# GNN, linear attention and expert layer on one core: attention moved into the edge stage, later stages in chunks of seven tiles

## What was changed

- project keeps h and its scores alone. x streams through a ring of four chunks of seven tiles; normalising goes to ScalarE; the transposed normalised rows are stored (`turned`), and h with its score columns stays in `sums`, where it was written before to a buffer, and is stored to `node_rows` from there, with `gat_bias` added.
- q, k, v and the sums over k and v are made in attend_edges at pairs 4, 6, ... 198; the linear attention's output with its projection, and the residual sum (`mixed`), at 98 pairs spread from 214 to 475. The layer-normed x is stored as `residual`.
- The self loop scales the tile's own row of h in `sums` by its weight at the start of each of the first 98 pairs, so that `sums` is not zeroed first, and the edges add to it. The ring of `ps_tgt` is one bank instead of two, and `targets` come one group at a time.
- combine divides and adds the residual, join does the rest, both on seven tiles per VectorE instruction and chunk loads; GpSimd has no part in them any more.
- In the plan, the tables of pairs go through DRAM to lie on several partitions; one all-reduce and the zeroing of `big` are gone, and the order check of `dst` is made in project.

The diff, cut to its core:

```diff
+def project(nc, s, x, src_table, dst_row, dst, W, att_src, att_dst, gat_bias, w_norm1, w_qkv):
...
+                def columns(t):
+                    act.wait_ge(h_ready, t + 1)
+                    act.activation(s.sums[:, t, D:ROW], ps_h[:, t % 2, D:ROW], ACT.Copy, scale=h_scale[:, t:t + 1]).then_inc(cols_ready, 1)
+                    act.activation(s.scores[:, t, :].rearrange("p (a h) -> p a h", a=2),
+                                   ps_h[:, t % 2, D:WIDE].rearrange("p (a b) -> p a b", a=2)[:, :, 0:GH],
+                                   ACT.Copy, scale=h_scale[:, t:t + 1]).then_inc(cols_ready, 1)
...
+                in_turn([take_roots, normalise, copy_rT, columns], [0, 0, 2, 4], TILES)
...
+                        mm = pe.matmul(ps_h[:, t % 2, 0:WIDE], rT[:, t // CHUNK % 2, t % CHUNK, c * P:(c + 1) * P], w_ext[:, c, :],
+                                       start=(c == 0), stop=(c == C - 1))
+                    mm.then_inc(h_psum, 1)
+
+                in_turn([transpose_r, project_h], [0, 2], TILES)
...
-def attend_edges(nc, s, plan, out):
+KV_FIRST = 4
+KV_AT = {KV_FIRST + 2 * t: t for t in range(TILES)}
+KV_END = KV_FIRST + 2 * TILES
+MIX_FIRST = KV_END + 14
+MIX_AT = {MIX_FIRST + t * (PAIRS - 12 - MIX_FIRST) // TILES: t for t in range(TILES)}
+assert len(MIX_AT) == TILES
...
+                def own_row(n, j):
+
+                    if n < TILES:
+                        own = s.sums[:, n, 0:D].rearrange("p (h f) -> p h f", h=GH)
+                        v.tensor_tensor(own, own, self_w[:, n, :].unsqueeze(2).to_broadcast([P, GH, GF]), ALU.mult).then_inc(self_set, 1)
...
+                def elu(t):
+                    u = t % 2
+                    v.wait_ge(expd, t + 1)
+                    if t >= 2:
+                        v.wait_ge(acc_done, t - 1)
+                        v.wait_ge(q_stored[u], 16 * (t // 2))
+                    v.scalar_tensor_tensor(keys[:, u, :], ps_kv[:, 0:D], 0.0, exps[:, 0:D], ALU.max, ALU.add).then_inc(keys_ready, 1)
+                    v.scalar_tensor_tensor(q_out[:, u, :], ps_q[:, 0:D], 0.0, exps[:, D:2 * D], ALU.max, ALU.add).then_inc(q_ready, 1)
...
+                def divide(t):
+                    v.wait_ge(attended, t + 1)
+                    v.tensor_scalar(z[:, 0, :].rearrange("p (c j) -> p c j", c=C), att[:, :, P:P + 4], 1e-6, None, ALU.add).then_inc(z_step, 1)
...
+                    v.tensor_tensor(heads.rearrange("p (c j m) -> p c j m", c=C, j=4),
+                                    att[:, :, 0:P].rearrange("p c (j m) -> p c j m", j=4),
+                                    z[:, 1, :].rearrange("p (c j) -> p c j", c=C).unsqueeze(3).to_broadcast([P, C, 4, MF]),
+                                    ALU.mult).then_inc(heads_ready, 1)
+
+                def measure(t):
+                    v.wait_ge(hh_ready, t + 1)
+                    v.bn_stats(s.mix_stats[:, t, :], hh[:, t % 2, :]).then_inc(s.mix_stat, 1)
+
+                in_pairs([own_row, one_hot, fold, add_sum, score, leaky, weigh, look_up], [0, 1, 2, 6, 2, 2, 3, 0],
+                         [(KV_AT, 2, elu), (KV_AT, 6, keep_kv), (MIX_AT, 2, divide), (MIX_AT, 6, measure)])
...
+                def load_rT(t):
+                    c, i = t // CHUNK, t % CHUNK
+                    if t >= 2:
+                        act.wait_ge(kv_psum, t - 1)
+                    act.dma_start(rT[:, t % 2, :], s.turned[c * P:(c + 1) * P, i * D:(i + 1) * D]).then_inc(rT_in[t % 2], 16)
...
+                def exponents(t):
+                    u = t % 2
+                    act.wait_ge(kv_psum, t + 1)
+                    if t >= 1:
+                        act.wait_ge(q_ready, t)
+                    act.activation(exps[:, 0:D], ps_kv[:, 0:D], ACT.Relu, scale=-1.0).then_inc(bounded, 1)
+                    act.activation(exps[:, D:2 * D], ps_q[:, 0:D], ACT.Relu, scale=-1.0).then_inc(bounded, 1)
...
+                    if t >= 2:
+                        act.wait_ge(acc_done, t - 1)
+                    act.activation(values[:, u, :, 0:P], ps_kv[:, D:2 * D].rearrange("p (c n) -> p c n", c=C), ACT.Copy).then_inc(v_ready, 1)
...
+                    act.activation(exps, exps, ACT.Exp, scale=-1.0).then_inc(expd, 1)
...
+                def store_q(t):
+                    act.wait_ge(q_ready, t + 1)
+                    act.dma_start(s.queries[t * P:(t + 1) * P, :], q_out[:, t % 2, :]).then_inc(q_stored[t % 2], 16)
...
+                    act.dma_start(q_in[:, u, :], s.queries[t * P:(t + 1) * P, :]).then_inc(q_in_done[u], 16)
+                    rows_of = P if t < TILES - 1 else TAIL
+                    act.dma_start(x_row[0:rows_of, u, :], x[t * P:t * P + rows_of, :]).then_inc(x_in_done[u], 16)
...
+                    act.activation(xn[:, u, :], x_row[:, u, :], ACT.Identity, bias=s.ln_bias[:, t:t + 1],
+                                   scale=s.ln_scale[:, t:t + 1]).then_inc(xn_ready, 1)
...
+                    act.dma_start(s.residual[t * P:(t + 1) * P, :], xn[:, t % 2, :]).then_inc(xn_stored[t % 2], 16)
...
+                    act.activation(hh[:, t % 2, :], ps_out, ACT.Copy).then_inc(hh_ready, 1)
...
+                    act.dma_start(s.mixed[t * P:(t + 1) * P, :], hh[:, t % 2, :]).then_inc(mixed_stored[t % 2], 16)
...
+                in_pairs([bound, copy_hot, weights, store_blank], [1, 0, 1, 0],
+                         [(KV_AT, -3, load_rT), (KV_AT, 1, exponents), (KV_AT, 3, store_q),
+                          (MIX_AT, -3, load_mix), (MIX_AT, 0, normalise), (MIX_AT, 2, store_xn), (MIX_AT, 3, copy_headsT),
+                          (MIX_AT, 5, copy_hh), (MIX_AT, 6, store_hh)])
...
+                        pe.load(windows, plan.window[n // PAIR_RING:n // PAIR_RING + 1, j:j + 4])
                     w = pe.snap(windows[j % 4], min_val=0, max_val=WINDOWS - 1)
-                    from_item(pe, tgt_folded, n, 2, n - 1)
...
+                def kv_and_q(t):
+                    u = t % 2
+                    pe.wait_ge(rT_in[u], 16 * (t // 2 + 1))
+                    if t >= 1:
+                        pe.wait_ge(keys_ready, t)
+                        pe.wait_ge(q_ready, t)
+                        pe.wait_ge(v_ready, t)
+                    for c in range(C):
+                        pe.matmul(ps_kv[:, :], rT[:, u, c * P:(c + 1) * P], s.wq[:, c, D:3 * D], start=(c == 0), stop=(c == C - 1))
+                    for m in range(C):
+                        for c in range(C):
+                            mm = pe.matmul(ps_q[:, m * P:(m + 1) * P], s.wq[:, c, m * P:(m + 1) * P], rT[:, u, c * P:(c + 1) * P],
+                                           start=(c == 0), stop=(c == C - 1))
+                    mm.then_inc(kv_psum, 1)
...
+                    for m in range(C):
+                        mm = pe.matmul(acc[:, m, :], keys[:, u, m * P:(m + 1) * P], values[:, u, m, :],
+                                       start=False, stop=(t == TILES - 1), skip_group_check=True)
+                    mm.then_inc(acc_done, 1)
...
+                    for c in range(C):
+                        mm = pe.matmul(ps_acc[:, c * (P + 4):(c + 1) * (P + 4)], q_in[:, u, c * P:(c + 1) * P], s.kv[:, c, :],
+                                       start=True, stop=True)
+                    mm.then_inc(attended, 1)
...
+                    for c in range(C):
+                        mm = pe.transpose(ps_turn[:, c * P:(c + 1) * P], heads[:, c * P:(c + 1) * P], s.ident[:, :])
+                    mm.then_inc(headsT_psum, 1)
...
+                    if t >= 1:
+                        pe.wait_ge(hh_ready, t)
+                    pe.matmul(ps_out, s.ident[:, :], xn[:, u, :], start=True, stop=False)
+                    pe.matmul(ps_out, s.ones[0:1, :], bout[0:1, :], start=False, stop=False)
+                    pe.wait_ge(headsT_ready, t + 1)
...
+                in_pairs([turn_hot, target_scores, sum_pair], [0, 0, 3],
+                         [(KV_AT, 2, accumulate), (KV_AT, 0, kv_and_q),
+                          (MIX_AT, 4, project_out), (MIX_AT, 2, turn_heads), (MIX_AT, 0, attend)])
...
+def combine(nc, s):
...
+                def divide(c):
+                    heads = tiles(c).rearrange("p t (h f) -> p t h f", h=GH)
+                    v.tensor_tensor(heads, heads, rden[:, c * CHUNK:(c + 1) * CHUNK, :].unsqueeze(3).to_broadcast([P, CHUNK, GH, GF]),
+                                    ALU.mult).then_inc(divided, 1)
+
+                def add_residual(c):
+                    v.wait_ge(divided, c + 2)
+                    v.wait_ge(loaded[c % 3], 16 * (c // 3 + 1))
+                    v.tensor_tensor(tiles(c), tiles(c), xn[:, c % 3, :, :], ALU.add).then_inc(summed, 1)
+
...
+                in_turn([divide, add_residual, measure], [0, 1, 2], CHUNKS)
...
 def join(nc, s, x, gamma, beta, w_norm2, out):
...
+                def mix(c):
+                    v.wait_ge(gained, (c + 1) * CHUNK)
+                    v.wait_ge(loaded[c % 2], 32 * (c // 2 + 1))
```

(156 more changed lines are left out.)

979 lines of the change are left out of this document (440 added, 539 removed).

## What the kernel has to compute

```python
def gat_layer(x, src, dst, W, att_src, att_dst, bias):     # src, dst with self loops appended
    h = (x @ W).reshape(n, H, F)                           # H = 4, F = 64
    e = leaky_relu(sum(h * att_src)[src] + sum(h * att_dst)[dst], 0.2)
    ex = exp(e - segment_max(e, dst)[dst])
    alpha = ex / (segment_sum(ex, dst)[dst] + 1e-16)
    return segment_sum(h[src] * alpha, dst).reshape(n, H * F) + bias

def gnn(x):  return relu(layernorm(gat_layer(x) + x) * ln_gamma + ln_beta)

def linear_attention(x, w_qkv, w_out, b_out):              # 8 heads of 32
    q, k, v = x @ w_qkv
    q = elu(q) + 1; k = elu(k) + 1
    kv = einsum('bnhd,bnhm->bhdm', k, v)
    z = 1 / (einsum('bnhd,bhd->bnh', q, k.sum(axis=1)) + 1e-6)
    return einsum('bnhd,bhdm,bnh->bnhm', q, kv, z) @ w_out + b_out

def mix(x):  h = x + linear_attention(rmsnorm(x, w_norm1)); return h + rmsnorm(h, w_norm2)

xn = layernorm(x)
x = x + gnn(xn) + mix(xn)
x = x + experts(layernorm(x))       # router, top 2 of 8, two matmuls with gelu
```

## Baseline

| | |
|---|---|
| median of 3 runs | 5169.21 us (5168.05 to 5175.06) |
| the profiled execution | 5165.2 us, its span 5163.5 us |
| busy, share of the span | TensorE 61%, its weight load 48%, VectorE 53%, ScalarE 22%, GpSimd 49% |
| mean granted TensorE clock | 0.774 of full speed |
| DMA | 543.14 MB, mean 105 GB/s |

### One profiled run, no edit

The page is one execution under the profiler, slowest core; times in us unless marked ns, Lnnn a source line. Parts: engine busy times, 40 slices in busy tenths (PEclk is TensorE's granted clock), DMA queues, the critical chain, the costliest instruction groups (busy, mean ns, idle before and its releaser), DMA issues. The chain is left out here.

```text
span 5163.5 us, 79324 instructions
## 1 busy us (share of the span) xinstructions
PE 3157.4 (61%) x17248; PEld 2501.5 (48%) x17249; DVE 2752.6 (53%) x6993; ACT 1144.2 (22%) x3323; POOL 2551.6 (49%) x2690
## 2 busy tenths in 40 slices
PE   4999166666666767777775555300444000999998
PEld 3777144445445555555554444200233000999997
DVE  6555444555555555666666766788323100555554
ACT  2444011111111222222221111233222000333332
POOL 3000177777777777777772222344000565444444
PEclk9999587787888888888886665555555555999999
DMA  4111144454545444444442333333110433444443
GB/s 142 56 57 58 60 138 139 140 144 139 145 138 144 144 142 142 143 142 139 125 125 84 94 90 90 97 122 124 42 38 31 159 115 108 69 71 70 72 71 57
DMA packets 367615, 543.14 MB, mean 105 GB/s; under 512 B 65388, under 2 KB 299964, under 8 KB 367278
## 3 DMA queue, kind: packets, MB, share of 16 engines
q0 software_dynamic: 114496, 265.49, 21.0%
q1 hardware_dynamic: 205214, 227.03, 14.4%
q10 hardware_dynamic: 47728, 48.55, 2.7%
HBM read 396.24 MB, written 145.82 MB: 105 GB/s over the span
## 5 line engine op out<-in xcount | busy, mean ns | idle before, releaser
L1009 POOL DMA_INDIRECT rows<-node_rows,index x1564 | 1619.9, 1036 | 476.4 <-issue 461.8
L1154 PE MATMUL ps_sum<-msg,hot 128*128 128x260 f32 x3904 | 1223.2, 467 | 16.1 <-DVE big L1093 1.1
L1154 PEld LDWEIGHTS ps_sum<-msg,hot 128*128 128x128 f32 x3904 | 858.6, 231 | 174.9 <-issue 25.7
L1060 DVE TENSOR_SCALAR hotT<-targets,pair_node_id 128x512 bf16 x488 | 194.1, 398 | 900.4 <-SPq L969 899.5
L1133 PE MATMUL ps_hot<-ident_h,hotT 128*128 128x128 bf16 x1952 | 220.8, 244 | 700.2 <-DVE hotT L1060 700.1
L1084 DVE TENSOR_TENSOR msg<-rows,msg 128x1024 f32<-128x1024 f32 x488 | 603.1, 1236 | 17.1 <-issue 2.7
L1133 PEld LDWEIGHTS ps_hot<-ident_h,hotT 128*128 128x128 bf16 x1952 | 146.3, 109 | 876.1 <-DVE hotT L1060 782.0
L1860 POOL DMA_INDIRECT out_dram<-big,x_rows x204 | 350.9, 1720 | 440.3 <-DVE big L1952 394.8
L1107 ACT ACTIVATE e<-e 128x16 f32<-128x16 f32 x488 | 105.3, 216 | 1561.0 <-DVE e L1078 1535.8
L1886 PEld LDWEIGHTS x_ps_hT<-x_rowsT,x_w_now 128*128 128x128 f32 x3264 | 398.8, 193 | 11.5 <-DVE x_w_now L1930 1.1
L1886 PE MATMUL x_ps_hT<-x_rowsT,x_w_now 128*128 128x128 f32 x3264 | 399.8, 276 | 0.7 <-DVE x_w_now L1930 0.7
(11 more groups left out here) (272 smaller groups left out, 5061.3 us busy)
## 6 DMA issues: line engine op xcount, KB each, us to landing
targets<-dst_row SPq DMA_DIRECT2D x66, 768.0 KB, 4.4
expert_in<-c_blank ACTq DMA_DIRECT2D x51, 520.0 KB
x_rows<-expert_in SPq DMA_DIRECT2D x204, 130.0 KB, 2.1
rows<-node_rows,index POOLq DMA_INDIRECT x1564
node_rows<-h_out SPq DMA_DIRECT2D x98, 132.0 KB
h_row<-node_rows SPq DMA_DIRECT2D x98, 132.0 KB, 2.1
queries<-q_out SPq DMA_DIRECT2D x98, 128.0 KB, 1.7
q_in<-queries SPq DMA_DIRECT2D x98, 128.0 KB, 2.1
```

Of the source, the lines that this page charges most:

```text
L1009: g.indirect_dma_start(rows[:, j, k, :], None, s.node_rows, bass.IndirectOffsetOnAxis(ap=index[:, b, j * G + k:j * G + k + 1], axis=0)).th ...
L1060: v.tensor_scalar(hotT[:, j % 2, :], targets[:, bass.ds(here, 1), :].rearrange("p j n -> p (j n)"), plan.node_id[:, bass.ds(n, 1)], None, ...
L1154: mm = pe.matmul(ps_sum[:, j % 2, 0:SUM], hot[:, j % MSGS, k * P:(k + 1) * P], msg[:, j % MSGS, k, :], start=(k == 0), stop=(k == G - 1))
```

## Timing with the edit

The edit saved 18.5% of the run time.

The kernel takes 4216.59 us (median of 10 runs) against 5171.8 us before (10 runs): a ratio of 0.8151, 95% interval 0.8142 to 0.816. Two runs of after (6344 and 14459 us) and one of before (5518 us) were slow ones, and the ratio is of the others. The profiled executions have spans of 5163.5 and 4212.2 us.

| stage | before, us | after, us | difference |
|---|---|---|---|
| project, to its last instruction | 533.3 | 163.1 | -370 |
| check and plan, to the first gather | 84.5 | 42.5 | -42 |
| edge stage, from the first gather | 2109.3 | 2196.7 | +87 |
| combine | 577.3 | 89.4 | -488 |
| join | 323.1 | 187.0 | -136 |

A forecast was written before the change was run, and what follows sets the result against it. Per-tile chains were taken to bound project, combine and join, and GpSimd's gathers the edge stage. The terms summed as 5169 - 325 - 38 - 605 + 35 = 4236, predicted as 4240 us, range 4150 to 4400.

The forecast's parts named there:

- Project, forecast at -325 us: In project, removing two transposes and h leaves 1.7 us a tile, ending near 205 us instead of 534: -325 us.
- The plan, forecast at -38 us: The plan loses the dst wait, the memset and small steps, but gains a trip of tables through DRAM: -38 us.
- Combine and join, forecast at -605 us: Combine falls from some 570 to about 100 us, join from some 335 to about 200, by seven-tile VectorE passes: -605.
- The edge stage, forecast at +35 us: In the edge stage, moved work hides under gathers, except for nearly full TensorE and in-order waits between engines: +35 us.
- TensorE near full in the late pairs: In the edge stage, attention output adds about 1.1 us of TensorE where a pair has only 3.6 us of gather time.

## Looking back

### Why the prediction was right, and where two of its terms were not

The prediction was 4240 us, 23 more than the 4216.6 measured, and its range held the time. The main cause of the outcome is the one that it rested on: q, k, v and the attention's output moved under the gathers. The edge stage lasts as long as GpSimd takes to issue 1564 gathers, one after the other without a wait for the other engines (1707 us of gathers and 476 between them, of 2197), and the other engines stand idle for part of it. With the same work done ahead of and behind the pairs the kernel took 5384.2 us, 1168 more and also more than the 5171.8 of before; inside the pairs it lengthens the edge stage from 2146 us, measured without it, to 2197. That the sum came within 23 us is in part luck: project, the plan, combine and join gave 68 us more than forecast, and the edge stage took 52 more.

*Project, forecast at -325 us, was -370.* The mechanism was right, and the term too small. It was an estimate of 1.7 us a tile for what stays, and some 38 us of start, to end near 205 us. VectorE's 98 instructions that take h out of PSUM run from 25.0 to 162.1 us, 1.41 us a tile, and follow each other by 1.14 us at the end of the stage, which is 163 us long.

*The plan, forecast at -38 us, was -42*; the wait of 16.4 us and the zeroing of 21.3 us that were named are gone from it.

*Combine and join, forecast at -605 us, were -624.* They are now VectorE passes against chunk loads, as forecast. What the prediction left open is which half of the change gives this. With both stages one tile at a time the kernel took 4289 us and the two stages 65 us more, so seven tiles per instruction is a tenth of it. The rest went with the work that left the stages: done behind the pairs, the attention's output alone took 572 us.

*The edge stage, forecast at +35 us, was +87, and for another reason.* This is the step that failed. The prediction priced the stage by TensorE near full in the late pairs and by in-order waits between the engines, and left the gathers as long as they were. TensorE did rise to 86% busy there, at a clock of 0.96 where the stage had 0.83, but no gather waited for a slot longer than the usual 0.3 us. Instead the gather itself rose from 1036 to 1091 ns, and 1564 times 55 ns are 86 us. A gather that begins in the midst of a VectorE instruction that weighs rows is held up until that instruction ends, and ends 0.82 us after it. Added up, this hold was 138.6 us before and 224.4 after, which is 86 of the 87. With the weighing cut into four instructions the mean gather fell to 976 ns, the hold to 39 us, the edge stage to 2089 us and the kernel to 4117 us, so the hold is shown to lengthen the stage, and not only to coincide with it.

Why more gathers are held is argued from the waits. Before, VectorE waited 900 us in all for groups to arrive, so the weighing mostly fell on the same gather of four: 36% of the fourth gathers were over 1.2 us and 3 to 6% of the others. Now it has more to do and waits 236 us, the weighing starts at other moments, and 27, 14, 18 and 26% of the four are that long.

The Trainium skill, "SBUF — State Buffer", section "Who interferes with whom", has the rule: a VectorE instruction with two inputs in SBUF contends with a GpSimd instruction that reads SBUF, and of two that contend the second to start waits for the first to end. The trace agrees where the gather is second: the weighing reads rows and weights from SBUF, the gather its index, and the ends of the gathers over 1.2 us follow the weighing's by 813 to 824 ns. It does not show the other direction: a weighing takes 1.22 to 1.30 us whether or not a gather is running when it starts. The same section infers that a `tensor_tensor` does not stall the descriptor generation of GpSimd's DMAs; the indirect gathers measured here did wait for one.

Transfers and engine work each set this off: the work without its transfers lengthened the stage by 45 us, the transfers alone by 27 (in an execution 11 us above the median of its runs). What stays open is what moved the weighing in the 37 us that came without any of the moved work (2146 against 2109). There too the hold grew, from 139 to 175 us, and where VectorE waited for a group's arrival it began the pair 2.8 us after the group's last gather, in the median, and 2.0 before. Targets fetched for each group, the self loop on VectorE and the unrolled sync engine were not tried apart.

### What to carry to other kernels

Where one engine issues without a pause and bounds a stage, work of the others can be moved under it almost for nothing, if it comes in pieces and its waits leave that engine alone: here the work took 1235 us outside the stage and lengthened it by 50 inside. Check what the bounding engine shares with the fillers, by comparing the duration of its own instruction before and after, and what ran when the long ones began. If an instruction off the critical path holds such a shared thing, try cutting it: four of 0.42 us in the place of one of 1.23 cost VectorE 100 us and gave the kernel 99.

### What the runs showed of the hardware that was not expected

An indirect gather by GpSimd, 946 ns at the median, is held for the rest of a VectorE `tensor_tensor` with two SBUF operands that has been running for 0.05 us or more when the gather starts. GpSimd gets in between two such instructions that follow each other closely: with four of 421 ns in a row the gathers averaged 976 ns, and 4 of 1564 were over 1.2 us.

What is read matters, and not only the length. Of the gathers of the kernel after that began at least 0.05 us into an instruction and 0.15 us before its end, all 379 in the weighing were held (over 0.96 us), and all 7 in the product of the self loop, 0.42 us long and with both operands in SBUF too; of 137 in the `tensor_tensor` that adds `ps_sum`, as long but with one operand in PSUM, none was. The one-hot's `tensor_scalar`, with one tensor operand, held 17 of 40, by up to 0.13 us; why those is not shown.

With more work TensorE was granted a higher clock. In the edge stage it was busy 83% of the time at a mean granted clock of 0.95 with the moved work, and 83% at 0.94 with that work without its transfers; it was busy 68% at 0.83 before, 67% at 0.85 with all of the moved work left out, and 67% at 0.82 with its transfers alone. A ps_sum matmul record took 415 and 419 ns on average in the first two, and 467, 466 and 473 in the others.
